# Upper halves of the transposed loads issued from GpSimd's queue instead of ACT's

## The chip, the cores and the metric

The kernel runs on one core of a Trainium2 chip. Its time is the device time of one execution in microseconds (us). Before the change the median of 3 runs is 1255.48 us, from 1254.47 to 1259.93.

## What is computed

The reference is one layer of a graph network with a residual. `x` is 8192 x 128, `adj` 8192 x 8192 (about 268 MB in float32), `W` 128 x 128:

```python
h = jnp.maximum(_layernorm(x, axis=-1), 0.0)
A_hat = adj + jnp.eye(adj.shape[0], dtype=adj.dtype)
d_inv_sqrt = jnp.sum(A_hat, axis=1) ** (-0.5)
A_norm = d_inv_sqrt[:, None] * A_hat * d_inv_sqrt[None, :]
out = jax.nn.relu(A_norm @ (h @ W.T))
x + out
```

The row sums of `adj` (the degrees) are needed before the product, on both sides of it.

## The kernel before

**Tiling.** The 8192 nodes are cut into 16 strips of 512, and `adj` with them into 16 x 16 blocks of 512 x 512. TensorE multiplies a block by `S`, the normalised and rectified rows of one strip, scaled by that strip's factor (degree to the power -1/2). For this the block must lie transposed in a pool of 14 homes: 2048 matmul records in all, 8 for a block. A strip's row sums cover its whole row of blocks, so `S` of a strip is ready only when all loads of that row have been summed.

**Loads.** A load fills one of five `raw` buffers. There are 416 of them, in four kinds. `far` loads (120) are summed alone and not kept; their blocks come again later as `again` loads (104), which are transposed and not summed. `band` (96) and `lower` (96) loads are both summed and transposed. The last three kinds are the kept ones: 296 loads, each a quarter of a run of 1 to 4 blocks, at 4 blocks 1 MB with rows of 2 KB. A far load is one DMA, issued by SP (`load_rows`). A kept load is four DMAs of 32 partitions each (`load_quadrants`): quadrants 0 and 1 are issued by SP, quadrants 2 and 3 by ACT, all counted on one semaphore of the buffer, `raw_in`.

**What frees a buffer.** `raw_free` (lines 480 to 487) makes the issuing queue wait until the buffer's former load has been summed (by ACT, or for a few loads by VectorE) and transposed (by VectorE). `raw_there` (line 477) is the wait for the load itself. VectorE transposes by 32 x 32 (line 685) into the pool, and waits there for TensorE to free the homes. ACT sums by an activation with an accumulating output (line 637), four for a kept load, one for a far load. When a strip's sums are complete, VectorE folds them (lines 719 to 737), TensorE mixes them (line 813), VectorE adds 1 for the degree (line 742), GpSimd makes the factor and scales `S` (lines 600 and 604). GpSimd also makes the layer norm's reciprocal deviation and shift (lines 592, 595) and adds the identity to diagonal blocks (line 584).

**The order of the work** is written out beforehand. `Plan` steps through a model of the engines in 0.1 us, with fixed costs, and writes a timeline of events; each engine's program goes through it and takes its own events, in order. A fetch in the plan occupies the DMA engines for `Run.us()`, with a factor of 1.12 for kept loads, and for kept loads ACT for `US_ISSUE` = 0.75 us. ACT's program issues its halves in this order, between its sums:

```python
if e[0] == "fetch" and loads[e[1]][0].kept:
    raw_free(act, e[1])
    load_quadrants(act, e[1], (2, 3))
```

GpSimd's program takes the events `eye` (identity), `spread` (layer norm) and `scale`.

Of the kernel before, what the change touches and what calls it, by code (L numbers as in the profile page):

```python
# [10 lines left out]
P = 128  # L11
Q = 32
NQ = P // Q
# [6 lines left out]
RAW = 5  # L20
# [6 lines left out]

US_LAND = 2.5
US_BLOCK = 3.5
US_ISSUE = 0.75  # L30
# [5 lines left out]
class Run:  # L36
# [19 lines left out]
    def us(self):  # L56

        packet = 4 * P * self.width
        return (1.12 if self.kept else 1.0) * P * 4 * self.elements / packet * (packet / 27200 + 0.018) / 16


class Plan:


    def __init__(self, G):
# [37 lines left out]
        t, step = 10.0, 0.1  # L103
# [49 lines left out]
        while len(self.blocks) < G * G or dve_jobs or act_jobs or pe_jobs or holder:  # L153
# [24 lines left out]
            if dma <= t and None in raw_busy:  # L178
# [28 lines left out]
                if run is not None:  # L207
# [7 lines left out]
                    if run.kept:  # L215
                        act = max(act, t - step) + US_ISSUE
# [129 lines left out]
def gcn_kernel(nc, x, adj, w, out):  # L346
# [15 lines left out]
    with ctx:  # L362
# [49 lines left out]
        raw_in = [sem(f"raw_in{k}") for k in range(RAW)]  # L412
        w_in = sem("w_in")
# [35 lines left out]
        uses, former = [], []  # L449
        for n, k in enumerate(slots):  # L450
            uses.append(slots[:n].count(k))
            former.append(max((m for m in range(n) if slots[m] == k), default=None))
# [24 lines left out]
        def raw_there(eng, n):  # L477
            eng.wait_ge(raw_in[slots[n]], 16 * NQ * (uses[n] + 1))
# [10 lines left out]
        def load_quadrants(eng, n, quadrants):  # L489
            run, part = loads[n]  # L490
            first, past = run.first * P, (run.first + run.width) * P
            for q in quadrants:
                to = raw[slots[n]][Q * q:Q * (q + 1), 0:run.elements].rearrange("r (u e) -> r u e", u=SUB)
                eng.dma_start(to, adj_v[run.strip, part, q][:, :, first:past]).then_inc(raw_in[slots[n]], 16)  # L494

        def load_rows(eng, n):
            run, part = loads[n]
            a, q, together = part
            first, past = run.first * P, (run.first + run.width) * P
            to = raw[slots[n]][:, 0:run.elements].rearrange("p (q e) -> p q e", q=together)  # L500
            eng.dma_start(to, adj_rows[run.strip, a][:, q:q + together, first:past]).then_inc(raw_in[slots[n]], 16 * NQ)
# [34 lines left out]
        def _(sp):  # L536
            sp.dma_start(w_rows, w[:, :]).then_inc(w_in, 16)
            fins = stores = 0
            for e in timeline:
                if e[0] == "fetch":  # L540
                    raw_free(sp, e[1])
                    if loads[e[1]][0].kept:
                        load_quadrants(sp, e[1], (0, 1))
# [25 lines left out]
        def _(pool):  # L569
# [7 lines left out]
            for e in timeline:  # L577
                if e[0] == "eye":
# [31 lines left out]
        def _(act):  # L610
# [4 lines left out]
            for e in timeline:  # L615
                if e[0] == "fetch" and loads[e[1]][0].kept:
                    raw_free(act, e[1])
                    load_quadrants(act, e[1], (2, 3))
                elif e[0] == "x":
# [220 lines left out]
```

## Time and profile before

| | before |
|---|---|
| median of 3 runs | 1255.48 us (1254.47 to 1259.93) |
| the profiled execution | 1257.02 us |
| its span, first to last instruction | 1255.2 us |
| mean granted TensorE clock | 0.906 |
| TensorE matmuls busy | 949.9 us (76%) |
| VectorE busy | 705.6 us (56%) |
| ACT busy | 654.9 us (52%) |
| GpSimd busy | 79.8 us (6%) |
| DMA | 368.90 MB, mean 294 GB/s |
| SP's DMA queue (q1), ACT's (q10), share of 16 engines | 60.5%, 37.4% |

Times in the profile are microseconds of the span; PE is TensorE's matmuls, DVE is VectorE, ACT ScalarE, POOL GpSimd, and SPq or ACTq the queue of instructions of an engine that issue DMAs. Instructions that issue DMAs are not counted as busy. "Idle before" is the time in which an engine did nothing ahead of an instruction, and the name behind the arrow is what ended it.

### The profile page before, as it was taken

How to read it: one execution, taken by the hardware profiler on the slowest of the kernel's cores; microseconds unless marked ns; L12 is line 12 of the kernel's file. 1: busy time of each engine (PE TensorE's matmuls, PEld its weight loads, DVE VectorE, ACT ScalarE, POOL GpSimd, SP SyncE). 2: the span in 40 equal slices, each digit the busy share in tenths (PEclk: the TensorE clock that was granted, in tenths of full speed). 3: DMA queues.
4: the chain of work that ended last, by engine and by line, in shares of the span. 5: the costliest groups of instructions: out<-in, count | busy, mean ns of one | idle time of the engine just before them, and what ended most of it. 6: DMA issues, size and time to landing. Idle time of an engine off the chain costs nothing.

```text
span 1255.2 us, 10947 instructions
## 1 busy us (share of the span) xinstructions
PE 949.9 (76%) x2305; PEld 421.3 (34%) x2305; DVE 705.6 (56%) x1028; ACT 654.9 (52%) x1809; POOL 79.8 (6%) x135
## 2 busy tenths in 40 slices
PE   0103338399996556779996799699999999888597
PEld 0001113144442222334442343244444444433343
DVE  0331533667774444477764657678688775645621
ACT  7777778677777666777755256670277100000001
POOL 0101101000001011100001110110020000000000
PEclk9957679699998879789997899899999999899799
DMA  9999999999999899999999989999999999878922
GB/s 368 365 349 354 308 371 357 315 296 286 307 303 327 224 344 338 311 324 295 300 310 272 318 243 310 319 302 339 330 305 315 316 264 286 240 211 226 273 74 59
DMA packets 226897, 368.90 MB, mean 294 GB/s; under 512 B 23952, under 2 KB 95760, under 8 KB 226832
## 3 DMA queue, kind: packets, MB, share of 16 engines
q1 hardware_dynamic: 136976, 231.86, 60.5%
q10 hardware_dynamic: 89856, 136.35, 37.4%
q8 instruction: 19, 0.31, 0.1%
q14 instruction: 46, 0.38, 0.1%
HBM read 363.92 MB, written 4.19 MB: 293 GB/s over the span
## 4 chain that ended last, share of the span: by engine, by line
DMA 34%; PE 29%; ACT 13%; issue 10%; DVE 7%; ACTq 6%; SPq 2%; POOL 0%; DVEq 0%; POOLq 0%
DMA raw<-adj 30%; PE acc L798 28%; ACT total L637 7%; DVE pool L685 6%; ACTq L494 5%; ACT raw L637 4%; DMA lower_sums<-x 2%; DMA xg<-x 1%; SPq L494 1%; DMA out<-xg 1%; PE aux L823 1%; SPq L522 1%; ACT S L648 1%; ACTq L522 0%; SPq L561 0%
## 5 line engine op out<-in xcount | busy, mean ns | idle before, releaser
L798 PE MATMUL acc<-pool,S 128*128 128x512 f32 x2048 | 929.6, 615 | 209.2 <-DVE pool L685 154.4
L685 DVE STREAM_TRANSPOSE pool<-raw 128x512 f32<-128x512 f32 (+3 forms) x724 | 613.8, 903 | 324.5 <-DMA raw<-adj 259.5
L798 PEld LDWEIGHTS acc<-pool,S 128*128 128x128 f32 x2048 | 401.3, 198 | 715.5 <-issue 659.1
L637 ACT ACTIVATE total<-raw 128x512 bf16<-128x512 f32 (+3 forms) x716 | 418.8, 586 | 229.8 <-ACT total L637 92.6
L637 ACT ACTIVATE raw<-raw 128x1280 f32<-128x1280 f32 (+7 forms) x116 | 160.4, 1383 | 86.6 <-DMA raw<-adj 59.3
L656 ACT ACTIVATE aux<-aux,factor 128x128 f32<-128x128 f32 x64 | 17.8, 341 | 255.8 <-DVE pool L685 148.0
L637 ACT ACTIVATION_READ_ACCUMULATOR total<-raw 128x1 f32 x716 | 133.7, 187 | 0.0
L584 POOL TENSOR_TENSOR pool<-pool,ident 128x128 f32<-128x128 f32 x64 | 27.1, 455 | 697.3 <-DVE pool L685 697.3
L823 PE MATMUL aux<-wT,total 128*128 128x128 f32 x128 | 20.4, 310 | 34.4 <-DVE total L766 25.5
L813 PE MATMUL aux<-near_sum,same_row 128*32 128x4 f32 x128 | 4.0, 184 | 53.6 <-DVE near_sum L737 53.6
L648 ACT ACTIVATE S<-xg,shift,rstd 128x128 f32<-128x128 f32 x64 | 26.3, 480 | 20.0 <-POOL shift L595 12.6
L699 DVE BATCH_NORM_STATS2 stats<-xg 128x6 f32<-128x128 f32 x64 | 13.8, 278 | 37.6 <-DMA xg<-x 37.6
L823 PEld LDWEIGHTS aux<-wT,total 128*128 128x128 f32 x128 | 18.5, 217 | 44.4 <-DVE total L766 29.7
L692 DVE TENSOR_REDUCE far_sums<-raw 128x1 f32<-128x1280 f32 (+2 forms) x4 | 6.1, 1520 | 41.9 <-DMA raw<-adj 41.9
L766 DVE TENSOR_TENSOR total<-acc,parked 128x512 f32<-128x512 f32 x15 | 10.0, 669 | 26.9 <-PE acc L798 15.3
L813 PEld LDWEIGHTS aux<-near_sum,same_row 128*32 128x32 f32 x128 | 2.6, 109 | 65.6 <-DVE near_sum L737 58.8
L746 DVE TENSOR_TENSOR lower_sums<-aux,lower_sums 128x512 f32<-128x512 f32 x8 | 5.5, 692 | 33.9 <-DMA lower_sums<-x 21.7
L746 DVE TENSOR_TENSOR xg<-aux,xg 128x512 f32<-128x512 f32 x8 | 5.5, 691 | 32.4 <-DMA xg<-x 25.4
L592 POOL TENSOR_TENSOR rstd<-variance,minus_half 128x4 f32<-128x4 f32 x16 | 16.2, 1011 | 113.7 <-DVE variance L707 113.7
L600 POOL TENSOR_TENSOR factor<-degree,minus_half 128x4 f32<-128x4 f32 x16 | 16.2, 1014 | 91.6 <-DVE degree L742 91.6
L637 ACT ACTIVATION_READ_ACCUMULATOR raw<-raw 128x1 f32 x116 | 21.6, 187 | 0.0
L604 POOL TENSOR_TENSOR S<-S,factor 128x512 f32<-128x512 f32 x16 | 16.6, 1039 | 1.3
(27 smaller groups left out, 76.5 us busy)
## 6 DMA issues: line engine op xcount, KB each, us to landing
raw<-adj SPq DMA_DIRECT2D x436, 256.0 KB
raw<-adj ACTq DMA_DIRECT2D x432, 256.0 KB
raw<-adj SPq DMA_DIRECT2D x28, 768.0 KB
raw<-adj SPq DMA_DIRECT2D x32, 640.0 KB
raw<-adj SPq DMA_DIRECT2D x12, 1024.0 KB
raw<-adj SPq DMA_DIRECT2D x16, 704.0 KB
raw<-adj SPq DMA_DIRECT2D x56, 192.0 KB
raw<-adj ACTq DMA_DIRECT2D x56, 192.0 KB
```

Of the source, the lines that this page charges most:

```text
L494: eng.dma_start(to, adj_v[run.strip, part, q][:, :, first:past]).then_inc(raw_in[slots[n]], 16)
L584: last = nc.gpsimd.tensor_tensor(out=own, in0=own, in1=ident[:].rearrange("p (a r) -> p a r", a=NQ), op=ALU.add)
L592: nc.gpsimd.tensor_tensor(out=rstd[:], in0=variance[:], in1=minus_half[:], op=ALU.pow).then_inc(rstd_ready, 1)
L600: nc.gpsimd.tensor_tensor(out=factor[:, g, :], in0=degree[:, g, :], in1=minus_half[:], op=ALU.pow).then_inc(factor_ready, 1)
L604: nc.gpsimd.tensor_tensor(out=S[:, g], in0=S[:, g], in1=factor[:, g, :].unsqueeze(2).broadcast_to([P, SUB, D]), op=ALU.mult).then_inc(s_re ...
L637: nc.scalar.activation(to, rows_of(n)[:, u], ACT.Copy, accum_out=sum_home(n)[:, u:u + 1]).then_inc(act_summed, 1)
L648: last = nc.scalar.activation(S[:, g, s, :], xg[:, s, :], ACT.Relu, bias=shift[:, s:s + 1], scale=rstd[:, s:s + 1])
L656: last = nc.scalar.activation(part, part, ACT.Relu, scale=factor[:, i, s:s + 1])
L685: last = nc.vector.transpose(to, of)
L699: last = nc.vector.bn_stats(stats[:, s, :], xg[:, s, :])
L798: last = nc.tensor.matmul(acc[s["bank"]][:], S[:, j, t, :], pool_t[:, SUB * home + t].rearrange("p m r -> p (m r)"), start=k == s["begin"] ...
L823: last = nc.tensor.matmul(aux[:, s * D:(s + 1) * D], total[:, s * P:(s + 1) * P], wT[:], start=True, stop=True)
```

## The change

Quadrants 2 and 3 of the kept loads are issued by GpSimd, at the same events of the timeline, behind the same wait for the buffer. They have semaphores of their own, `raw_in_high`, so `raw_there` waits for two of them for a kept load; a row load now adds 32 to `raw_in` where it added 64. In the plan, ACT no longer pays `US_ISSUE`, and the factor of kept loads goes from 1.12 to 1.06. The events' times in the plan follow from these numbers, so the order of the timeline can change with them.

```diff
--- before.py
+++ after.py
@@ -25,9 +25,9 @@
 HELP = 1
 
 
+KEPT = 1.06
 US_LAND = 2.5
 US_BLOCK = 3.5
-US_ISSUE = 0.75
 US_FOLD, US_MIX, US_DEGREE, US_SCALE = 1.8, 0.9, 0.4, 2.4
 US_X, US_STORE, US_STORE_LAG, US_EYE = 4.5, 4.0, 3.0, 2.4
 US_TURN_LAG, US_MIX_LAG, US_SCALE_LAG = 0.6, 3.0, 1.0
@@ -56,7 +56,7 @@
     def us(self):
 
         packet = 4 * P * self.width
-        return (1.12 if self.kept else 1.0) * P * 4 * self.elements / packet * (packet / 27200 + 0.018) / 16
+        return (KEPT if self.kept else 1.0) * P * 4 * self.elements / packet * (packet / 27200 + 0.018) / 16
 
 
 class Plan:
@@ -212,8 +212,6 @@
                     raw_order[slot] = 0.0
                     put(fetched_at, "fetch", n)
                     dma = max(dma, t - step) + run.us()
-                    if run.kept:
-                        act = max(act, t - step) + US_ISSUE
                     raw_busy[slot] = {k for k, on in (("turn", run.kept), ("sum", run.summed)) if on}
                     self.loads.append((run, run.parts[part]))
                     flight.append((dma + US_LAND, n))
@@ -410,6 +408,7 @@
         aux = pb("aux")
 
         raw_in = [sem(f"raw_in{k}") for k in range(RAW)]
+        raw_in_high = [sem(f"raw_in_high{k}") for k in range(RAW)]
         w_in = sem("w_in")
         x_in = sem("x_in")
         x_out_in = [sem(f"x_out_in{r}") for r in range(2)]
@@ -446,8 +445,9 @@
         fin_ready = sem("fin_ready")
 
         slots = plan.slots
-        uses, former = [], []
+        uses, former, high_uses = [], [], []
         for n, k in enumerate(slots):
+            high_uses.append(sum(slots[m] == k and loads[m][0].kept for m in range(n + 1)) if loads[n][0].kept else 0)
             uses.append(slots[:n].count(k))
             former.append(max((m for m in range(n) if slots[m] == k), default=None))
         act_no, dve_no, turn_no, eye_no = {}, {}, {}, {}
@@ -475,7 +475,9 @@
             all_turned[loads[n][0]] = max(k, all_turned.get(loads[n][0], 0))
 
         def raw_there(eng, n):
-            eng.wait_ge(raw_in[slots[n]], 16 * NQ * (uses[n] + 1))
+            eng.wait_ge(raw_in[slots[n]], 32 * (uses[n] + 1))
+            if high_uses[n]:
+                eng.wait_ge(raw_in_high[slots[n]], 32 * high_uses[n])
 
         def raw_free(eng, n):
             m = former[n]
@@ -486,19 +488,19 @@
             if m in turn_no:
                 eng.wait_ge(turned, turn_no[m])
 
-        def load_quadrants(eng, n, quadrants):
+        def load_quadrants(eng, n, quadrants, signal):
             run, part = loads[n]
             first, past = run.first * P, (run.first + run.width) * P
             for q in quadrants:
                 to = raw[slots[n]][Q * q:Q * (q + 1), 0:run.elements].rearrange("r (u e) -> r u e", u=SUB)
-                eng.dma_start(to, adj_v[run.strip, part, q][:, :, first:past]).then_inc(raw_in[slots[n]], 16)
+                eng.dma_start(to, adj_v[run.strip, part, q][:, :, first:past]).then_inc(signal, 16)
 
         def load_rows(eng, n):
             run, part = loads[n]
             a, q, together = part
             first, past = run.first * P, (run.first + run.width) * P
             to = raw[slots[n]][:, 0:run.elements].rearrange("p (q e) -> p q e", q=together)
-            eng.dma_start(to, adj_rows[run.strip, a][:, q:q + together, first:past]).then_inc(raw_in[slots[n]], 16 * NQ)
+            eng.dma_start(to, adj_rows[run.strip, a][:, q:q + together, first:past]).then_inc(raw_in[slots[n]], 32)
 
         def rows_of(n):
             run = loads[n][0]
@@ -540,7 +542,7 @@
                 if e[0] == "fetch":
                     raw_free(sp, e[1])
                     if loads[e[1]][0].kept:
-                        load_quadrants(sp, e[1], (0, 1))
+                        load_quadrants(sp, e[1], (0, 1), raw_in[slots[e[1]]])
                     else:
                         load_rows(sp, e[1])
                 elif e[0] == "x":
@@ -575,7 +577,10 @@
             pool.wait_ge(ident_ready, 1)
             pool.wait_ge(consts_ready, 2)
             for e in timeline:
-                if e[0] == "eye":
+                if e[0] == "fetch" and loads[e[1]][0].kept:
+                    raw_free(pool, e[1])
+                    load_quadrants(pool, e[1], (2, 3), raw_in_high[slots[e[1]]])
+                elif e[0] == "eye":
                     run = e[1]
                     home = run.homes[run.strip - run.first]
                     pool.wait_ge(turned, all_turned[run])
@@ -613,10 +618,7 @@
             sums = fins = 0
             junk_no = []
             for e in timeline:
-                if e[0] == "fetch" and loads[e[1]][0].kept:
-                    raw_free(act, e[1])
-                    load_quadrants(act, e[1], (2, 3))
-                elif e[0] == "x":
+                if e[0] == "x":
                     if e[1] >= 1:
                         act.wait_ge(h_ready, e[1])
                     nodes_in(act, xg, e[1], x_in, (2, 3))
```

## Rows read from the trace of the kernel before

**Rows 1.** Busy us of each engine in stretches of the span: windows, instructions in brackets.

```profile
0.00:250.00 250.00, 78.94 (x181) 33.16 (x182) 84.73 (x130) 186.56 (x419) 21.80 (x41) 0.78 1.01 349
250.00:376.00 126.00, 125.16 (x292) 55.17 (x291) 88.71 (x91) 90.86 (x279) 0.00 (x0) 1.00 1.06 298
376.00:545.00 169.00, 109.26 (x250) 46.00 (x248) 83.09 (x136) 119.46 (x314) 19.78 (x32) 0.83 1.00 312
545.00:660.00 115.00, 113.27 (x264) 49.80 (x264) 80.11 (x119) 77.97 (x240) 1.69 (x4) 0.97 1.06 302
660.00:815.00 155.00, 122.86 (x289) 53.12 (x290) 97.19 (x162) 78.14 (x236) 19.66 (x32) 0.89 1.03 293
815.00:1004.00 189.00, 189.00 (x470) 83.19 (x469) 148.21 (x224) 84.10 (x260) 16.83 (x26) 1.00 1.06 318
...
sum 1255.20, PE 949.89 PEld 421.30 DVE 705.62 ACT 654.90 POOL 79.76; mean PE 118.74 PEld 52.66 DVE 88.20 ACT 81.86 POOL 9.97
```

**Rows 2.** Waits of SP's queue, whole span: us in total, times, longest.

```profile
SPq L494 <- ACT total L637: 243.5, 121, 3.7
SPq L487 <- DVE pool L685: 153.9, 91, 5.4
...
SPq L494 <- ACT raw L637: 106.0, 55, 7.9
```

**Rows 3.** Timeline of ACT, 306.9 to 311: start, us, instruction, idle before and releaser.

```profile
306.93 0.63 ACT L637 ACTIVATE total<-raw 128x512 bf16<-128x512 f32 x1 [0.99 <-ACT total L637]
...
309.52 0.85 ACTq L494 DMA_DIRECT2D raw<-adj  x2
310.47 0.63 ACT L637 ACTIVATE total<-raw 128x512 bf16<-128x512 f32 x1 [0.99 <-ACT total L637]
```

**Rows 4.** Windows again: without sums on ACT, and with them.

```profile
858.00:889.00 31.00, 31.00 (x73) 13.68 (x72) 24.42 (x32) 0.00 (x0) 0.00 (x0) 1.00 1.06 353
282.00:313.00 31.00, 31.00 (x74) 13.73 (x73) 22.00 (x22) 23.11 (x72) 0.00 (x0) 1.00 1.06 287
```

**Rows 5.** Timeline of VectorE, 570 to 632: two of five waits for TensorE.

```profile
576.01 4.86 DVE L685 STREAM_TRANSPOSE pool<-raw 128x512 f32<-128x512 f32 x8 [2.39 <-PE acc L798]
...
589.74 4.95 DVE L685 STREAM_TRANSPOSE pool<-raw 128x1024 f32<-128x1024 f32 x6 [1.92 <-PE acc L798]
```

**Rows 6.** Waits of all engines, whole span.

```profile
PE acc L798 <- POOL S L604: 54.7, 11, 12.9
...
DVE band_sums L719 <- ACT total L637: 24.8, 11, 3.5
...
DVE far_sum L725 <- ACT total L637: 6.6, 4, 2.6
```

**Rows 7.** Waits of all engines from 815 to 1004, VectorE's fold.

```profile
DVE band_sums L719 <- ACT total L637: 8.2, 4, 3.5
```

**Rows 8.** Timeline from 477 to 482, fold of strip 6 and the next matmuls.

```profile
477.73 0.17 DVE L719 TENSOR_REDUCE band_sums<-lower_sums 128x16 f32<-128x16 f32 x1 [3.43 <-ACT total L637]
...
481.26 1.12 PE L798 MATMUL acc<-pool,S 128*128 128x512 f32 x2 [2.50 <-POOL S L604]
```

**Rows 9.** DMA issues of ACT's queue: count, KB each.

```profile
raw<-adj ACTq DMA_DIRECT2D x432, 256.0 KB
...
raw<-adj ACTq DMA_DIRECT2D x56, 192.0 KB
...
raw<-adj ACTq DMA_DIRECT2D x48, 128.0 KB
...
raw<-adj ACTq DMA_DIRECT2D x56, 64.0 KB
```

**Rows 10.** Groups by shape: GpSimd's longest, busy us and mean ns after the bar.

```profile
L604 POOL TENSOR_TENSOR S<-S,factor 128x512 f32<-128x512 f32 x16 | 16.6, 1039 | 1.3
```

**Rows 11.** Groups by shape: two widths of the transposes.

```profile
L685 DVE STREAM_TRANSPOSE pool<-raw 128x512 f32<-128x512 f32 x516 | 328.3, 678 | 88.2 <-DMA raw<-adj 62.1 <-PE acc L798 25.5
L685 DVE STREAM_TRANSPOSE pool<-raw 128x1024 f32<-128x1024 f32 x136 | 165.7, 1224 | 78.9 <-DMA raw<-adj 49.7 <-PE acc L798 28.5
```

## The prediction

> **What bounds the kernel now.** I read the busy time by stage first [rows 1]. It shows a kernel with two bounds that take turns. From 250 to 376, from 545 to 660 and from 815 to 1004 TensorE is busy for 125.2 of 126, 113.3 of 115 and 189.0 of 189 us: there the matmuls set the pace. In the other stretches before 815 it idles a good deal (171 us in the first 250, 60 us from 376 to 545, 32 us from 660 to 815), because the strips whose degrees are needed for S are still being loaded and summed. The DMA share stands between 1.00 and 1.06 in all of them, but the rate goes from 293 to 349 GB/s, so the share alone doesn't say that the DMA engines could do no more.
>
> The waits of SP's queue say what a new load waits for [rows 2]: a raw buffer. It is freed by ACT's row sums (243.5 and 106.0 us of waiting, the two largest rows with ACT) more than by VectorE's transposes (153.9 us). ACT's own order of time shows what a load costs it [rows 3]: from one first sum at 306.93 to the next at 310.47 is 3.54 us, which is four sums and, between the last of one load and the first of the next, 0.99 us in which ACT issues its two DMAs (0.85 us by the issue row). That idle time is not work of ACT's: it is the issue. Whether the DMA engines could go faster is read where ACT sums nothing [rows 4]: from 858 to 889 the same wide loads of 1.05 MB come at 353 GB/s, one per 2.97 us; from 282 to 313, with ACT busy, at 287 GB/s, one per 3.65 us. And TensorE's own pace is read from VectorE's waits for a free pool buffer [rows 5]: at 576.01 and at 589.74 a run of four blocks finds no room until the matmuls free one, so four blocks take 13.73 us, 3.43 us each, and a wide load is one block.
>
> So a wide load costs 3.54 us on ACT, 3.43 us on TensorE, 2.97 us on the DMA engines. ACT is the slowest of the three, by a little where TensorE has work and by much where it has not.
>
> Where TensorE idles, ACT's lateness is a direct wait too [rows 6]: VectorE stands at the fold of a strip's sums for ACT's last sum, 24.8 us in 11 waits and 6.6 us in 4. The degree, the scale of S on GpSimd and the next matmuls hang on that fold. Of these 31.4 us, 8.2 us lie in 815 to 1004, where TensorE is full anyway [rows 7], so 23.2 us lie in front of an idle TensorE. The end of strip 6 shows the chain [rows 8]: the fold starts at 477.73 after 3.43 us of waiting for ACT, and TensorE starts again at 481.26, released by the scale.
>
> **The change, part by part.** *Removed from ACT*: the issues of the upper halves, 432 + 56 + 48 + 56 = 592 DMAs in 296 pairs [rows 9]; at 0.99 us a pair [rows 3] that is 293 us of ACT's time, and with it ACT's standing at a buffer that isn't free yet. ACT then takes 3.54 - 0.99 = 2.55 us for a wide load, less than the 2.97 us of the DMA engines, and no longer falls behind within a strip. What this is worth differs by stage:
> - At the strip ends the 23.2 us of fold waits go. Something stays: the last load's own sums begin when it lands, as do its transposes. I take 0.5 us for each of some 10 strips and count 18 us (bounds 5 and 23).
> - Buffers come free sooner at the same places, so the next strip's loads start sooner. Most of that is the delay just counted; I add 5 us (bounds 0 and 15).
> - From 250 to 376 ACT's 3.54 us is replaced by TensorE's 3.43 us: 0.11 us for each of some 36 loads is 4 us, and about 1 us for the rest. From 545 to 660 and from 815 to 1004 nothing: VectorE already waits for TensorE there. That is 5 us (bounds 0 and 8).
>
> *Added to GpSimd*: the same 592 issues, in its order of instructions. No row shows a DMA issued by GpSimd in this kernel. The nearest rows below are ACT's issues, 0.85 us for two, 0.43 us each [rows 3]; above, GpSimd's longest instruction, 1.04 us [rows 10]. I take the upper value, since it is GpSimd's own: 2.08 us for a pair, 616 us in all. GpSimd has 79.8 us of other work in 1255 [rows 1], so the room is there, and a pair fits in 2.97 us. Narrow loads (the 28 of 64 KB a DMA [rows 9]) would land in about a quarter of the wide loads' time, so there GpSimd sets the pace, but at 2.08 us a load this is no worse than ACT's pair of issues and four short sums today. Delay of the second half: up to 1 us, covered by the other loads that lie ahead of it in the queues. What is queued behind on GpSimd: the scale, the identity and the normalisation. TensorE waits for the scale 11 times [rows 6]; each may come behind the pair in issue, up to 2.08 us, on average half when GpSimd is issuing about 60% of the time, so some 0.4 us to 0.6 us each: 4 to 6 us, of which I count 4 as a loss (bounds 0 and 23, which is 11 times 2.08 us). Where nothing is issued behind a strip (the far loads of the first strips go through SP alone) it is nothing.
>
> *The transfers themselves*: the bytes, the rows of 2 KB and the 16 engines stay. From which side the descriptors come could make them slower or faster; no row says. I take 0. The written order of the kernel before puts about 75 wide loads' worth of kept loads where TensorE idles, 223 us at 2.97 us, half of it upper halves; a tenth either way would be 11 us, which I keep for the range.
>
> *New semaphores*: a turn or a sum waits on two instead of one. The second wait is a short instruction of the queue, which runs ahead of the engine under a sum of 0.6 us: 0.
>
> *The plan*: without 0.75 us of issue on ACT and with kept loads at 1.06 instead of 1.12 of the base time, the written order places fetches sooner and gives fewer sums to VectorE. A wide load is planned at 3.16 us instead of 3.34 us, nearer to the 2.97 us of rows 4. It can move single loads either way; I take 0 with 8 us to both sides.
>
> **A rule that speaks against the change.** The two widths of the transposes differ by 512 elements and 546 ns (1224 against 678) [rows 11], so VectorE moves one element of a partition in about 1.07 ns. The Trainium skill (SBUF — State Buffer, Who interferes with whom) says that a VectorE instruction in a 2-port mode locks GpSimd out of a shared port, which starves the descriptors of DMAs issued there, and names copies, casts and operations with a scalar as those that can enter it. By that page the transposes would leave GpSimd alone and the sum stands; were they to hold the port, it would be the last rival below.
>
> **Sum.** 18 + 5 + 5 - 4 = 24 us. The profiled execution took 1257.0 us (1.8 us around its span of 1255.2), 1.5 us above the median of the three runs, so 1231.5 on the median's scale: I say 1232.
>
> **Rivals.**
> - *Little moves (chance 0.16, 1252 us).* The fold and the buffers wait for the transposes as soon as ACT is early; the 153.9 us of SP's waits for VectorE speak for it, the 15 folds that wait for ACT and for nothing else speak against. Of the 24 us only the 5 of the full stretches less 1 or 2 would be left.
> - *GpSimd's issue is the new bound (0.11, about 1290 us).* This ends slower. It decides from the point where a pair no longer fits: 1.49 us an issue for the DMA engines' 2.97 us, 1.72 us for TensorE's 3.43. By the total: at 1.9 us, 592 issues are 1125 us, plus 80 of its own work, 30 at the start and 55 after the last load: 1290. At 1.04 us nothing of it happens. Speaking for it: nothing here has this price.
> - *GpSimd's order is the new wait (0.07, about 1275 us).* A scale stands behind a fetch whose buffer isn't free: SP's mean wait for ACT is 2.0 us (243.5 in 121 [rows 2]), with a pair of 2.08 us that is 4.1 us for each of 11 scales, 45 us, against a gain of 24. It takes the written order to put a fetch right ahead of most scales.
> - *More than counted (0.07, 1205 us).* The upper halves move a tenth faster and the gains at the strip ends lie at their upper bounds: 24 + 11 + 5 + 10 = 50 us.
> - *Transposes keep GpSimd from issuing (0.03).* The pair then comes on top of about 2.4 us of transposes (two of 1224 ns), 4.5 us a wide load against 3.43: over 200 us for the 216 wide loads, some 1450 us.
>
> **Chances and range.** The forecast has 0.56. About 0.5% (6 us) is what a measurement can tell from no change. Faster is the forecast and the case of more: 0.63; within 0.5%: 0.16; slower: 0.21. The forecast's own range is 1208 to 1249: down, all gains at their upper bounds and the loss at none (46 us); up, half of the gains and twice the loss (6 us). To hold 8 in 10 the range takes in the case of little change and reaches into the slower rivals: 1200 to 1282.
>
> **What would show it.** In the new profile ACT's first sums of two wide loads should stand 2.6 to 3.0 us apart without the gap of 0.99 us; the waits of the fold for ACT should fall from 31.4 us to under 10; SP's waits should be put down to VectorE rather than to ACT; issues on GpSimd's queue should last 0.43 to 1.04 us each; loads in the full stretches should still come one per 3.43 us; TensorE's waits for the scale should stay under 65 us. An issue above 1.49 us, waits for the scale that double, or a rate in 858 to 889's kind of stretch below 340 GB/s would make the forecast wrong.

## The result, and the profile after

The changed kernel takes 1409.32 us (median of 4, 1408.51 to 1425.19) against 1257.7 us beside it: a ratio of 1.1225 [1.1129, 1.1321], some 150 us slower. The forecast was 1232 us. The profiled execution is the longest of the four, 1425.19 us with a span of 1423.4. Ratios, here and below, leave out executions that a disturbance lengthened, so they can differ a little from the ratio of the medians, which are of all.

The stages first, as in [rows 1]: windows of the changed kernel (PE, PEld, DVE, ACT and POOL busy, then granted clock, DMA share, GB/s; GpSimd's issues count as busy here, unlike those of SP and ACT).

```profile
0.00:250.00 250.00, 66.28 (x161) 27.83 (x161) 70.69 (x114) 177.11 (x395) 59.87 (x109) 0.77 1.02 326
250.00:376.00 126.00, 104.46 (x224) 44.59 (x224) 69.62 (x74) 76.15 (x238) 33.21 (x60) 0.90 1.05 251
545.00:660.00 115.00, 77.18 (x166) 32.65 (x165) 50.53 (x78) 73.26 (x206) 34.07 (x60) 0.82 1.03 267
815.00:1004.00 189.00, 158.16 (x364) 68.12 (x363) 113.67 (x148) 79.29 (x268) 69.68 (x123) 0.90 1.04 260
```

The three stretches in which TensorE was full before are no longer full, and the rate there fell from 298, 302 and 318 GB/s to 251, 267 and 260, while the DMA share still reads over 1.00. The same DMA engines are as busy and move less. TensorE, idle for 21.54 of the 126 us from 250, also shows a mean granted clock of 0.90 there where it had 1.00: part of the stretch is now at the lower of its two levels. The two windows of [rows 4] say the same of the rate (353 and 287 before; the work has shifted, so that ACT now sums in the first of them too):

```profile
858.00:889.00 31.00, 29.10 (x69) 12.75 (x68) 20.95 (x26) 13.95 (x56) 9.89 (x20) 1.00 1.09 252
282.00:313.00 31.00, 28.87 (x64) 12.29 (x63) 17.74 (x20) 19.29 (x61) 7.75 (x14) 0.94 1.05 260
```

The waits of the changed kernel, all engines, whole span (us in total, times, longest), with the lines that answer to [rows 6]:

```profile
DVE pool L687 <- DMA raw<-adj: 480.2, 174, 28.4
...
ACT total L639 <- DMA raw<-adj: 314.5, 138, 49.1
...
PE acc L800 <- POOL S L609: 54.4, 13, 9.4
...
DVE band_sums L721 <- ACT total L639: 32.2, 11, 8.3
...
DVE far_sum L727 <- ACT total L639: 2.9, 4, 1.0
```

VectorE's waits for a load were 259.5 us before, and ACT's rose from 39.3 us to 314.5. Both engines that empty the buffers now wait for the loads. SP's waits of [rows 2] are now mostly VectorE's, as forecast, but VectorE stands still for a load more than for anything else:

```profile
SPq L489 <- DVE pool L687: 482.1, 169, 10.2
SPq L496 <- DVE pool L687: 172.5, 67, 8.2
```

ACT's timeline, to be held against [rows 3] (start, us, instruction, idle before and what ended it):

```profile
300.67 0.63 ACT L639 ACTIVATE total<-raw 128x512 bf16<-128x512 f32 x1 [0.45 <-DMA raw<-adj]
...
318.42 0.63 ACT L639 ACTIVATE total<-raw 128x512 bf16<-128x512 f32 x1 [1.44 <-DMA raw<-adj]
...
320.13 0.63 ACT L639 ACTIVATE total<-raw 128x512 bf16<-128x512 f32 x1
...
322.59 0.61 ACT L639 ACTIVATE total<-raw 128x512 bf16<-128x512 f32 x1
```

The issue gap is gone: where two loads lie ready, the third sum of one and the third of the next stand 2.46 us apart (320.13 to 322.59). But from 300.67 to 318.42 four loads take 17.75 us, 4.44 each, and every gap between their sums is ended by a load. And GpSimd's issue is cheap; the page's group (busy us, mean ns of one, idle before):

```profile
L496 POOL DMA_DIRECT2D raw<-adj x592 | 328.3, 556 | 819.6 <-ACT total L639 316.6
```

So 0.556 us an issue. GpSimd stands idle for 819.6 us before them, most of it until ACT or VectorE frees a buffer: it waits for buffers more than they wait for it.

Last, the DMA queues from 250 to 376 (packets, MB, share of 16 engines), first before, where q10 is ACT's queue, then after, where q0 is GpSimd's:

```profile
q1 hardware_dynamic: 10296, 18.74, 53.4%
q10 hardware_dynamic: 10274, 18.71, 52.7%
```

```profile
q1 hardware_dynamic: 8660, 15.77, 54.8%
q0 software_dynamic: 4818, 15.80, 49.9%
```

Before, both halves are moved in equally many packets. After, GpSimd's half has the same bytes in little over half as many (the counts hold small completion packets too). Sizes of single packet records in the trace, counted apart from the page:

```
all loads        size    count   mean ns
before   SP      2048    57344     111
before   ACT     2048    55296     110
after    SP      2048    57344     138
after    GpSimd  4096    30080     247
```

SP's packets hold 2 KB and take longer than before (138 ns against 111). A wide load's packet from GpSimd holds two rows of 2 KB. That the rows of 2 KB "stay" is thus only half true. Whether this is the cause, the experiments had to tell.

### The profile page after: what moved, and what is told of

The parts are those of the page before. It is cut to its first block and busy times, and to the rows that moved or that the text cites. A ratio compares the mean times of both kernels' runs of the same rounds, so it can differ in the third digit from the quotient of the medians.

```text
span 1423.4 us, 11296 instructions
## 1 busy us (share of the span) xinstructions
PE 992.5 (70%) x2305; PEld 435.9 (31%) x2305; DVE 685.2 (48%) x915; ACT 674.9 (47%) x1887; POOL 408.2 (29%) x727
## 5 line engine op out<-in xcount | busy, mean ns | idle before, releaser
L800 PE MATMUL acc<-pool,S 128*128 128x512 f32 x2048 | 969.3, 635 | 292.4 <-DVE pool L687 218.1
L800 PEld LDWEIGHTS acc<-pool,S 128*128 128x128 f32 x2048 | 413.4, 205 | 826.3 <-issue 742.9
L639 ACT ACTIVATE total<-raw 128x512 bf16<-128x512 f32 (+3 forms) x752 | 434.8, 579 | 334.0 <-DMA raw<-adj 314.5
L496 POOL DMA_DIRECT2D raw<-adj x592 | 328.3, 556 | 819.6 <-ACT total L639 316.6
L639 ACT ACTIVATE raw<-raw 128x1280 f32<-128x1280 f32 (+7 forms) x119 | 164.4, 1382 | 74.2 <-DMA raw<-adj 74.0
L639 ACT ACTIVATION_READ_ACCUMULATOR total<-raw 128x1 f32 x752 | 140.3, 187 | 0.0
L825 PE MATMUL aux<-wT,total 128*128 128x128 f32 x128 | 23.4, 340 | 51.5 <-DVE total L768 42.3
L748 DVE TENSOR_TENSOR xg<-aux,xg 128x512 f32<-128x512 f32 x8 | 5.5, 687 | 31.4 <-DMA xg<-x 26.2
```

The source lines that it names most:

```text
L639: nc.scalar.activation(to, rows_of(n)[:, u], ACT.Copy, accum_out=sum_home(n)[:, u:u + 1]).then_inc(act_summed, 1)
L748: nc.vector.tensor_tensor(out=x_out[adds % 2], in0=aux[:].rearrange("p (t d) -> p t d", t=SUB), in1=x_out[adds % 2], op=ALU.add).then_inc( ...
L800: last = nc.tensor.matmul(acc[s["bank"]][:], S[:, j, t, :], pool_t[:, SUB * home + t].rearrange("p m r -> p (m r)"), start=k == s["begin"] ...
L825: last = nc.tensor.matmul(aux[:, s * D:(s + 1) * D], total[:, s * P:(s + 1) * P], wT[:], start=True, stop=True)
```

## The experiments

**The change in two parts.** Each edit is cut to its main lines. The theory at first: the slowdown comes with the issue from GpSimd; the rival: the new plan makes a bad order.

Plan alone, an edit of the kernel before:

```diff
-US_ISSUE = 0.75
+US_ISSUE = 0.0
-        return (1.12 if self.kept else 1.0) * P * 4 * self.elements / packet * (packet / 27200 + 0.018) / 16
+        return (1.06 if self.kept else 1.0) * P * 4 * self.elements / packet * (packet / 27200 + 0.018) / 16
```

> The changed plan (no issue time on ACT, factor 1.06 for kept loads) with ACT still issuing the upper halves. Theory A, the transfers issued by GpSimd are what is slow: 1240 to 1270 us, DMA rate in the full stretches 290 to 350 GB/s as before the change. Rival B, the order that the new plan writes is what is slow: 1380 us or more. If A holds, this run is the whole effect of the plan.

Measured: 1273.27 us, 1.018 [1.0122, 1.0238], a little above the first theory's range and far under the rival's. The plan alone costs some 22 us. Where, its waits show; VectorE's folds wait for ACT 61.0 us in all, against 31.4 before:

```profile
DVE band_sums L719 <- ACT total L637: 49.3, 12, 9.1
...
DVE far_sum L725 <- ACT total L637: 11.7, 4, 4.7
```

The new order gives ACT 752 short sums where it had 716: a plan that believes ACT free of issues loads it more, and here ACT still pays for them.

Issue alone (the change with the plan's two numbers put back to 1.12 and 0.75):

```diff
-KEPT = 1.06
+KEPT = 1.12
+                    if run.kept:
+                        act = max(act, t - step) + 0.75
```

> GpSimd issues the upper halves, and the plan keeps the numbers of before (0.75 us of issue on ACT, factor 1.12). Theory A: 1380 to 1430 us, as slow as the whole change, with 250 to 270 GB/s from 250 to 376 us. Rival B: 1225 to 1260 us. Rival C, scales and fetches stand in each other's way in GpSimd's order: between the two, about 1300 us, as the looser order moves them apart.

Measured: 1414.29 us, 1.1315 [1.1261, 1.137]. The issue alone is the slowdown. Its folds wait for ACT 2.5 us in 7 and 1.2 us in 3; its window shows what took the gain:

```profile
250.00:376.00 126.00, 106.29 (x229) 45.72 (x230) 75.92 (x79) 78.39 (x242) 33.59 (x61) 0.91 1.05 259
```

The third theory, that scales and fetches stand in each other's way in GpSimd's order, holds in part. GpSimd takes its events in order, and a fetch waits for its buffer. In the changed kernel's timeline from 840.7 to 853.5:

```profile
840.76 0.16 DVE L744 TENSOR_SCALAR degree<-aux 128x4 f32<-128x4 f32 x1 [2.08 <-PE aux L815]
...
849.92 1.18 POOL L496 DMA_DIRECT2D raw<-adj  x2 [0.88 <-ACT raw L639]
851.11 1.03 POOL L605 TENSOR_TENSOR factor<-degree,minus_half 128x4 f32<-128x4 f32 x1
...
853.32 1.22 PE L800 MATMUL acc<-pool,S 128*128 128x512 f32 x1 [8.99 <-POOL S L609]
```

The degree is there at 840.92, but GpSimd begins the factor at 851.11, behind six issues and its waits for their buffers, and TensorE stands for 8.99 us. Added up over the 16 strips, from a degree's end to its factor's start pass 45.5 us, against 8.6 before the change and 52.0 with the issue alone. TensorE waits 54.4 us for scales in the changed kernel and at most 31.1 of them for this; with the issue alone 98.8, at most 39.8 for this; before 54.7, at most 5.9. What it is worth in time no run separates, since the buffers that the fetches wait for come late with the loads.

All four quadrants from SP, with the changed plan: ACT relieved without GpSimd.

```diff
+                        load_quadrants(sp, e[1], (2, 3), raw_in_high[slots[e[1]]])
-                if e[0] == "fetch" and loads[e[1]][0].kept:
-                    raw_free(pool, e[1])
-                    load_quadrants(pool, e[1], (2, 3), raw_in_high[slots[e[1]]])
-                elif e[0] == "eye":
+                if e[0] == "eye":
```

> The changed kernel with SP issuing all four quadrants of a kept load, so neither ACT nor GpSimd issues any. ACT is relieved just as in the change, and all kept loads go through one hardware queue. If the relief of ACT is worth what the prediction counted (24 us), and A is right that GpSimd's transfers are what is slow: 1225 to 1245 us. If the relief is worth nothing: 1250 to 1265 us. If four issues in a row on SP (4 times 0.43 us, under the 2.97 us of a load) or the single queue cost something: above 1265 us. Rival B: 1380 us or more here too.

Measured: 1529.18 us (1508.52 to 1539.90), 1.2248 [1.2182, 1.2314]; 228 GB/s from 815 to 1004. A miss: one hardware queue is slower still. So GpSimd isn't needed to make transfers slow, and the loads had to be looked at alone.

**Loads without the kernel.** Six stretches of 32 wide loads into five buffers, with no sums and no matmuls: SP with ACT, SP with GpSimd, SP alone, GpSimd alone; then the first two again beside VectorE's transposes.

```diff
+PHASES = (("sp", "act", False), ("sp", "pool", False), ("sp", "sp", False), ("pool", "pool", False),
+          ("sp", "act", True), ("sp", "pool", True))
```

> Only loads: 32 wide kept loads of 1.05 MB a phase, five buffers, no sums, transposes or products, so the output is not the layer's (x is copied to it). Six phases one after the other: halves from SP and ACT; SP and GpSimd; all from SP; all from GpSimd; then SP and ACT, and SP and GpSimd, beside transposes on VectorE. Theory A: phase 1 and 3 at 340 to 360 GB/s, phase 2 at 250 to 290, also with nothing else running, and phase 6 like phase 2. Rival C (order on GpSimd): phase 2 as fast as phase 1, within 3%. Rival D, VectorE's transposes keep GpSimd from writing its descriptors: phase 2 as fast as phase 1, phase 6 slower than phase 5 by over 10%.

Measured, windows in this order (DVE and POOL busy, clock, DMA share, GB/s; the first begins with the start-up):

```profile
10.00:108.00 98.00, 0.00 (x0) 3.91 (x7) 1.00 1.03 337
125.00:215.00 90.00, 0.00 (x0) 24.29 (x45) 1.00 1.05 272
225.00:395.00 170.00, 0.00 (x0) 10.30 (x19) 1.00 1.04 219
400.00:520.00 120.00, 0.00 (x0) 56.47 (x104) 1.00 1.03 226
540.00:625.00 85.00, 82.74 (x67) 0.00 (x0) 1.00 1.06 350
640.00:745.00 105.00, 102.10 (x83) 30.24 (x55) 1.00 1.05 274
```

With nothing else running, SP and GpSimd move 272 GB/s where SP and ACT move 349 once under way (20 to 99). The transposes change neither (274 and 350), which ends the rival of transposes that hold GpSimd, and with no scale and no identity in GpSimd's queue its order can't be the cause of the low rate either. GpSimd alone is as fast as SP alone, which had been expected at 340 to 360: a miss. In the stretch of SP and GpSimd the halves of a load are far apart (issue to landing, median us, after the KB):

```profile
raw<-adj POOLq DMA_DIRECT2D x45, 256.0 KB, 8.1
raw<-adj SPq DMA_DIRECT2D x44, 256.0 KB, 17.6
```

With ACT in GpSimd's place the two land after 13.7 and 13.3 us. A load is there when its later half is.

**Halves of the partitions.** The same loads with other pairs of quadrants and other lengths of rows.

```diff
+PHASES = ((24, 4, {"sp": (0, 1), "act": (2, 3)}),
+          (40, 4, {"sp": (0,), "act": (1,)}),
+          (40, 4, {"sp": (0,), "act": (2,)}),
...
+          (24, 4, {"sp": (0, 3), "pool": (2, 1)}),
+          (16, 8, {"sp": (0, 1), "act": (2, 3)}),
+          (16, 8, {"sp": (0, 1), "pool": (2, 3)}),
...
```

> Only loads again, five buffers, nothing else running, so the output is not the layer's. Ten phases: (1) wide loads, quadrants 0 and 1 from SP, 2 and 3 from ACT; (2) loads of two quadrants in the same half of the partitions, 0 from SP, 1 from ACT; (3) the same with one quadrant in each half, 0 from SP, 2 from ACT; (4) SP alone in the order 0, 2, 1, 3; (5) SP 0 and 3, GpSimd 2 and 1; (6) rows of 4 KB, SP and ACT; (7) rows of 4 KB, SP and GpSimd; (8) rows of 1 KB, SP and ACT; (9) rows of 1 KB, SP and GpSimd; (10) SP alone, the same bytes as one DMA over 128 partitions with rows of 2 KB. Theory P: each half of the partitions takes at most some 223 GB/s, and GpSimd's packets of 4 KB get twice the turn of SP's 2 KB, so its half runs ahead and leaves the other alone. Then (2) 215 to 230, (3) 320 to 360, (4) 240 to 320, (5) above 290, (6) and (7) equal within 5%, (8) about 290, (9) below 245, (10) above 330 GB/s. Rival Q: one queue or GpSimd's descriptors can't feed the engines. Then (2) like (3), both above 320, (4) and (10) about 223, (7) below (6) by over 15%.

Measured (POOL busy, clock, DMA share, GB/s): SP and ACT as before; SP 0 with ACT 1; SP 0 with ACT 2; SP 0 and 3 with GpSimd 2 and 1; rows of 4 KB, SP with ACT, then SP with GpSimd; rows of 1 KB, SP with GpSimd; SP alone, each load one DMA over all 128 partitions.

```profile
10.00:70.00 60.00, 0.00 (x0) 1.00 1.06 359
85.00:165.00 80.00, 0.00 (x0) 1.00 1.07 207
185.00:232.00 47.00, 0.00 (x0) 1.00 1.06 353
...
365.00:445.00 80.00, 20.45 (x37) 1.00 1.05 241
470.00:545.00 75.00, 0.00 (x0) 1.00 1.03 331
575.00:655.00 80.00, 13.61 (x25) 1.00 1.03 325
...
745.00:815.00 70.00, 34.05 (x62) 1.00 1.09 236
835.00:885.00 50.00, 0.00 (x0) 1.00 1.05 387
```

Two queues that load into the same 64 partitions get 207 GB/s; the same two into different halves get 353. And SP alone moves 387 GB/s with loads that span all 128 partitions. So a half of the partitions is what caps, not a queue. That a single queue, which goes through the quadrants one after another, is held to that cap most of the time would explain 219 and 226 alone and the 1529 us above; but SP alone in the order 0, 2, 1, 3 gave only 235, just under its range of 240 to 320. The Trainium skill (SBUF — State Buffer, Door 1: The DMA port swizzle) says the same of partitions 0 to 63, which reach only 8 of the 16 ports and go towards some 218 GB/s; its section "Can I just issue two DMAs to hit both halves?" gives two DMAs to the two halves only 6% over a single one, where the streams of loads here move 353 GB/s through two queues, a half each, against 219 through one queue alone, and the measurement decides.

The lengths of rows gave the clue. With rows of 4 KB GpSimd is as good as ACT (325 against 331); with 2 KB it loses (272 against 349), with 1 KB more (236; SP with ACT gave 342, above the 290 expected). Mixing the halves between the two queues, expected over 290, gave 241: a miss, since it puts both queues in the same half at times.

**Turns.** If a DMA engine goes by turns, a packet from each queue, then queues of 2 KB and 4 KB give the upper half twice the bytes in a turn. Splitting the lower half over two queues should then balance it. As loads alone, and with the scratch for GpSimd's descriptors 16 times as large:

```diff
+PHASES = ((24, 4, {"sp": (0,), "act": (1,), "pool": (2, 3)}),
+          (24, 4, {"sp": (0, 1), "pool": (2, 3)}))
-SCRATCH = 1024
+SCRATCH = 16384
```

> Only loads, wide, five buffers, nothing else running, so the output is not the layer's; the scratch space for GpSimd's descriptors is 16 times as large as in the kernel. Phase 1: quadrant 0 from SP, 1 from ACT, 2 and 3 from GpSimd; phase 2: 0 and 1 from SP, 2 and 3 from GpSimd as in the change. Theory P (GpSimd's 4 KB packets get twice the turn of a 2 KB queue, and a half alone is capped): with two queues of 2 KB against one of 4 KB the halves keep step, so phase 1 at 330 to 370 GB/s; phase 2 at 260 to 280, as with the small scratch space. Rival Q (GpSimd's descriptors or their ring slow the engines): phase 1 below 300. Rival R (the small scratch space holds GpSimd's DMAs back): phase 2 above 320.

Measured: 285 GB/s with three queues (20 to 90 us), 271 with two (115 to 175). The larger scratch changes nothing; the balance helps little, and 330 had been expected. In the kernel (plan of before, SP quadrant 0, ACT 1, GpSimd 2 and 3):

```diff
-                        load_quadrants(sp, e[1], (0, 1), raw_in[slots[e[1]]])
+                        load_quadrants(sp, e[1], (0,), raw_in[slots[e[1]]])
+                if e[0] == "fetch" and loads[e[1]][0].kept:
+                    raw_free(act, e[1])
+                    load_quadrants(act, e[1], (1,), raw_in[slots[e[1]]])
```

> The layer, with the plan of before; kept loads: quadrant 0 from SP, 1 from ACT, 2 and 3 from GpSimd. GpSimd issues exactly what it issues in the change; only the two lower quadrants are spread over two queues, and ACT issues one DMA a load in place of two. Theory P: the transfers are back, and ACT is relieved by about half, so 1238 to 1255 us. Rival Q: as slow as the change, 1380 us or more, since GpSimd's part is the same. Rival C (GpSimd's order): 1290 us or more.

Measured: 1375.69 us, 1.098 [1.0903, 1.1057]. Equal bytes in a turn are not enough; this form of the theory fell. The third theory, GpSimd's order, had 1290 us or more, which holds: GpSimd still has fetches ahead of its scales, and TensorE waits 94.0 us for scales.

**ACT's relief by itself.** The kernel before, with a kept load's sums over half of each row, which frees ACT of about as much time a load as the issues take, with all transfers as they were; the degrees lack the other halves, so the output isn't the layer's:

```diff
+                    of = rows_of(n)[:, u]
+                    if run.kept:
+                        to, of = to[:, 0:run.width * P // 2], of[:, 0:run.width * P // 2]
-                    nc.scalar.activation(to, rows_of(n)[:, u], ACT.Copy,
+                    nc.scalar.activation(to, of, ACT.Copy,
```

> The kernel before, with ACT's sums of kept loads taken over half of each row (so the degrees are not the layer's): four sums of a wide load take about 1.6 us instead of 2.5 us, which relieves ACT by 0.86 us a wide load, nearly as the change meant to (0.99 us), with the transfers untouched. If that relief is worth what the prediction counted: 1225 to 1238 us. If ACT's lateness is covered by VectorE's and TensorE's waits: 1246 to 1258 us.

Measured: 1236.72 us, 0.9866 [0.9822, 0.991], 17 us faster. TensorE is then full from 250 to 376:

```profile
250.00:376.00 126.00, 126.00 (x295) 55.75 (x294) 88.55 (x91) 63.74 (x288) 0.00 (x0) 1.00 1.05 303
```

The same with the changed plan:

> The same short sums (degrees again not the layer's) with the changed plan, ACT still issuing the upper halves: about what the whole change would have been if GpSimd's transfers were as fast as ACT's. By the prediction 1218 to 1238 us. If the relief is worth nothing, the plan's loss of about 20 us stays: 1260 to 1280 us.

Measured: 1252.62 us, 1.0008 [0.9972, 1.0045], between the two ranges expected. The plan takes back all that the relief gives. Its parts: the factor 1.06 alone, with ACT's issue time kept in the plan.

> The kernel before with one number of the plan changed: the factor of kept loads 1.06 in place of 1.12, ACT's issue time still planned. If the 1.8% that the changed plan costs come from the factor: 1268 to 1280 us. If they come from ACT's missing issue time: 1248 to 1258 us. In between if from both.

Measured: 1264.46 us, 1.011 [1.006, 1.0159]. The factor alone costs about 14 us [7, 20] of the plan's 22.

**Unequal packets, without GpSimd.** Two theories were left: packets of unequal size get the halves out of step whichever queues carry them, or GpSimd's packets of two rows are slow in themselves. Loads alone again, with a row length for each queue (4 is 2 KB):

```diff
+PHASES = ((32, {"sp": (4, (0, 1)), "act": (8, (2, 3))}),
+          (32, {"sp": (8, (0, 1)), "act": (8, (2, 3))}),
+          (32, {"sp": (8, (0, 1)), "pool": (4, (2, 3))}),
+          (32, {"sp": (4, (0, 1)), "pool": (8, (2, 3))}),
+          (32, {"sp": (4, (0, 1)), "act": (4, (2, 3))}),
+          (32, {"sp": (4, (0, 1)), "pool": (4, (2, 3))}),
+          (32, {"sp": (4, (0, 1)), "act": (2, (2, 3))}),
+          (32, {"sp": (4, "rows")}),
+          (32, {"pool": (4, "rows")}))
```

> Loads of 1 MB alone, 32 in each of nine stretches, nothing computed; each queue has the row length named. Two theories of the slow halves are left. U: two halves in flight with packets of unequal size get out of step, whichever queues carry them. G: it is GpSimd's packets themselves, which put two rows of 2 KB together. Stretch 1, SP 2 KB rows lower with ACT 4 KB rows upper (no GpSimd): U 260 to 300 GB/s, G 335 to 355. Stretch 2, both 4 KB, SP and ACT: about 331 by either. Stretch 3, SP 4 KB rows with GpSimd 2 KB rows (its packets then 4 KB as well): U 320 to 335, G 260 to 285. Stretch 4, SP 2 KB with GpSimd 4 KB rows (one row a packet): U 260 to 285, G 325 or more. Stretch 5, SP and ACT 2 KB: 353; stretch 6, SP and GpSimd 2 KB: 272, by either. Stretch 7, SP 2 KB with ACT 1 KB rows in twice as many loads: U below 300, G above 330. Stretch 8, SP alone with four loads of all 128 partitions, one row of 2 KB each, in place of four loads of 32 partitions: both halves are then in flight in every load, so by the cap of a half of the partitions 340 to 390, by a cap of a single queue 235 or less. Stretch 9, the same from GpSimd alone: as stretch 8 by the cap of a half, 230 or less by a cap of the queue.

Measured, in this order (POOL busy, clock, DMA share, GB/s):

```profile
60.00:110.00 50.00, 0.00 (x0) 1.00 1.05 265
150.00:230.00 80.00, 0.00 (x0) 1.00 1.03 331
260.00:340.00 80.00, 24.17 (x44) 1.00 1.03 290
400.00:470.00 70.00, 17.85 (x34) 1.00 1.05 269
510.00:570.00 60.00, 0.00 (x0) 1.00 1.06 349
620.00:690.00 70.00, 19.79 (x36) 1.00 1.05 269
760.00:820.00 60.00, 0.00 (x0) 1.00 1.10 276
870.00:1130.00 260.00, 0.00 (x0) 1.00 0.26 102
1180.00:1830.00 650.00, 85.01 (x125) 1.00 0.15 51
```

SP with 2 KB beside ACT with 4 KB, no GpSimd at all, is as slow as SP beside GpSimd: 265 against 269, and 276 with 2 KB beside 1 KB. Equal rows on the same two queues give 349 and 331. Unequal packets suffice. They are not quite all of it: with 4 KB packets on both sides, but GpSimd's made of two rows, 290 stand against 331, under the range of the first theory and a little over that of the second. That stays open.

The last two lines are loads of all 128 partitions, one row of each, by which SP alone was to be fast. At 102 GB/s it is far slower; a cap of a single queue doesn't explain it, as SP alone moved 387 above. The DMA share of 0.26 is about four engines of 16, and such a load has the four quadrants as its outermost dimension, where the loads at 387 GB/s and a share of 1.05 have the partitions; that the one sets the other is likely, not shown. In the kernel:

```diff
-                to = raw[slots[n]][Q * q:Q * (q + 1), 0:run.elements].rearrange("r (u e) -> r u e", u=SUB)
-                eng.dma_start(to, adj_v[run.strip, part, q][:, :, first:past]).then_inc(raw_in[slots[n]], 16)
+                to = raw[slots[n]][:, u * width:(u + 1) * width]
+                eng.dma_start(to, adj_v[run.strip, part][:, :, u, first:past]).then_inc(raw_in[slots[n]], 16)
```

> The kernel before, with its plan, but a kept load is cut by its rows (four loads of all 128 partitions, one row of each) instead of by quadrants of 32 partitions, and SP issues all four; ACT issues none. H, a half of the partitions is what caps a queue, and ACT's issue time is worth what the short sums gave (17 us): no loss in the transfers, ACT freed of 0.99 us a load, so 1232 to 1245 us, with 300 GB/s or more from 250 to 376. S, a single queue is too slow whatever it loads (SP alone with all quadrants took 1529 us): 1450 us or more, under 240 GB/s from 250 to 376.

Measured: 3030.87 us, 2.4209 [2.4093, 2.4324], with 102 GB/s from 545 to 660. It tells nothing of the halves and didn't give the version that relieves ACT without a loss.

**Unequal packets in the kernel.** The kernel before, its plan and its queues; the lower halves of the loads four blocks wide are cut by columns, so SP's packets are 1 KB and ACT's 2 KB. As a control they are cut by rows into as many pieces, so all packets stay 2 KB.

```diff
+                middle = (past - first) // 2 if q < 2 and run.width == 4 else past - first
+                for c in range(0, past - first, middle):
+                    eng.dma_start(to[:, :, c:c + middle], adj_v[run.strip, part, q][:, :, first + c:first + c + middle]).then_inc(raw_in[slots[n]], 16)
```

> The kernel before, its plan, its queues and ACT's work as they were, no issue from GpSimd; only the lower halves of the loads four blocks wide are cut by columns, so that SP's packets are 1 KB while ACT's stay 2 KB. U, packets of unequal size in the two halves are the loss, and SP with 2 KB beside ACT with 1 KB gave 276 GB/s alone: 1340 to 1430 us and 255 to 285 GB/s from 250 to 376. G, the loss comes from GpSimd's queue or its packets of two rows: 1250 to 1275 us and 290 GB/s or more.

```diff
+                rows = SUB // 2 if q < 2 and run.width == 4 else SUB
+                for u in range(0, SUB, rows):
+                    eng.dma_start(to[:, u:u + rows], adj_v[run.strip, part, q][:, u:u + rows, first:past]).then_inc(raw_in[slots[n]], 16)
```

> The control to the kernel with lower packets of 1 KB: the same loads of SP's are cut into as many pieces, but by rows, so all packets stay 2 KB. U and G both: 1250 to 1275 us and 290 GB/s or more from 250 to 376. If it is 1340 us or more, the number of SP's loads and not the size of the packets makes the other slow.

Measured: 1372.29 us, 1.0992 [1.094, 1.1044], and the control 1270.69 us, 1.0171 [1.0133, 1.0208]. Their windows from 250 to 376, the unequal one first:

```profile
250.00:376.00 126.00, 114.52 (x252) 49.49 (x253) 81.28 (x83) 84.16 (x260) 0.00 (x0) 0.94 1.10 274
```

```profile
250.00:376.00 126.00, 121.61 (x283) 53.12 (x282) 85.20 (x88) 86.91 (x268) 0.00 (x0) 1.00 1.07 287
```

The control stays within its 1250 to 1275 us, though at 287 GB/s and not 290. The pieces themselves cost some 22 us; making their packets half as long as those of the other half costs 102 us more (1372.29 - 1270.69), on hardware queues that never changed. That packets of 1 KB are slow in themselves is not the reason: on both sides they gave 342 GB/s. So the cause is shown in the kernel too, for the larger part. The 42 us to the issue alone (1414.29) stay open; TensorE waits for scales 58.6 us here, and 98.8 there, where GpSimd also fetches. The Trainium skill (DMA: Bandwidth & Descriptors) says that a DMA engine goes round the queues and changes only between packets (Queues, rings and completion order), and that a packet of a DMA from GpSimd holds by preference at most 4096 bytes (SWDGE vs HWDGE vs iDMA). The packet records above agree with the size, and the halves that land after 8.1 and 17.6 us would fit the turns; why the sum of both falls, and not only the share of one, no run shows.

## Why the prediction was wrong

The direction was wrong, and one step made most of it.

- *The transfers themselves*: "the bytes, the rows of 2 KB and the 16 engines stay … I take 0", with 11 us to either side. This step failed. The rate fell from 349 to 272 GB/s with nothing else running, and to between 251 and 267 in the full stretches. As a rough estimate, a wide load of 1.05 MB at 255 GB/s takes 4.1 us, against TensorE's 3.43; if all 216 wide loads pay this, it is 0.68 x 216 = 147 us, and the issue alone measured 165 us (1.1315) with the relief already in it. Two things had been overlooked: that GpSimd's queue puts rows together in packets of 4 KB, and that the 353 GB/s of [rows 4] depend on packets of one size in both halves (349 with SP and ACT at 2 KB, 265 at 2 KB and 4 KB). The price was bounded by a tenth of 75 loads' upper halves; a change of queue has no nearest row in the trace, so that bound rested on nothing.
- *The plan*, taken as 0 with 8 us to both sides: mis-sized. It costs 22 us [15, 30] with ACT still issuing, and some 18 us with the relief in place (0.9866 to 1.0008). It takes away VectorE's help with the sums, and the folds wait for ACT again; that is why the changed kernel still shows 35.1 us of fold waits where under 10 were forecast. With GpSimd's issue no further cost is to be seen (1.1225 against 1.1315, the intervals overlap); that the slow transfers hide it is likely, not shown.
- *ACT's relief*, 18 + 5 + 5 = 28 us: the mechanism held, the size was too large. With GpSimd issuing under the old plan the fold waits fall from 31.4 to 3.7 us, though late loads have a part in that; with the short sums, at full rate, the folds wait for ACT 2.2 us. ACT takes 2.46 us for a load where 2.55 was forecast. In time the nearest run, the short sums, gave 17 us [11, 22], 0.6 of the forecast. It is only an estimate: it leaves ACT's waits at buffers, which the change removes, and shortens a strip's last sums, which the change does not.
- *GpSimd's issue*: 0.556 us, between the bounds of 0.43 and 1.04, of which the upper was taken. The rival in which the issue is the new bound from 1.49 us is dead.
- *GpSimd's order*, a loss of 4 us with at most 2.08 us a scale: this was mis-sized. A factor stood up to 10.19 us behind fetches, 45.5 us in all, and the rival with a chance of 0.07 had named just this, a scale behind a fetch whose buffer isn't free, at 45 us. That TensorE's waits for the scale stayed under 65 us, 54.4 in 13 against 54.7 in 11, was luck: other work on GpSimd had at most 5.9 us of them before and has up to 31.1 now. Under the old plan they are 98.8 us in 14.
- *Transposes that keep GpSimd from issuing*: dead by 274 against 272 GB/s.
- The prediction named a rate below 340 GB/s in a stretch like 858 to 889 as what would make it wrong; 252 stands there, if with sums on ACT in it now, and 272 against 349 with the loads alone. It had the right gauge and gave it no chance: no rival had slower transfers in it.
- A slip in its own range: 46 us of gain from 1255.5 make 1209 or 1210, not 1208.

## What to carry to other kernels

Moving a DMA to another queue is not only moving its issue: look at the packets that the queue makes, at whether the transfers beside it, into the other half of the partitions, make packets of the same size, and at what stands behind the issue on the new engine: a scale stood up to 10.19 us there behind fetches that waited for buffers. Measure the loads alone in both forms first, since a trace of the old queue has no row for the new one. And a planner's cost is a lever on the order of all engines: when one is lowered, see who gets the work that the model now believes to be free.

## What was not expected of the hardware

- Two queues into the same 64 partitions: 207 GB/s; into different halves: 353. One queue with loads over all 128 partitions: 387.
- Packets of 2 KB beside 4 KB, in the two halves: 265 GB/s with SP and ACT, 269 with SP and GpSimd; equal ones 349 (2 KB) and 331 (4 KB).
- A DMA from GpSimd issues in 0.556 us and puts rows of 2 KB together in packets of 4 KB.
- A load of all 128 partitions with four quadrants outermost kept about four of the 16 DMA engines busy (share 0.26) and moved 102 GB/s; from GpSimd 51 (share 0.15).
- Open: the 290 against 331 GB/s with packets of 4 KB on both sides, what in unequal packets slows the sum of both halves, and how much of the time GpSimd's order costs. No version was found that beats both kernels; the short sums' 1236.72 us only show what ACT's relief would be worth if the transfers kept their rate.
